# Half 0's expert products between W0's rows: each chunk's transfer holds W0, x and the expert tables

**Profiler page.** How to read it: one execution, slowest core, us unless ns; L and a number is a source line. 1 busy time by engine, 2 the same in 40 slices (tenths; PEclk the granted TensorE clock), 3 DMA queues, 4 the chain that set the end, 5 groups by cost and what they waited for, 6 DMA issues and landing times.

```text
span 66.4 us, 903 instructions
## 1 busy us (share of the span) xinstructions
PE 62.1 (94%) x308; PEld 50.4 (76%) x308; DVE 45.5 (69%) x100; ACT 27.9 (42%) x51; POOL 14.0 (21%) x30
## 2 busy tenths in 40 slices
PE   2989999999999999999999999999999999999930
PEld 1317577899999888788888888888888888888920
DVE  1039499779799999999996999999999530000000
ACT  5330778499934210530069508400003305944720
POOL 4000252988300294000009601300000000000000
PEclk9999999999999999999999999999999999999999
DMA  0799999999999999999993000000000000694462
GB/s 0 195 282 358 368 355 312 407 447 429 424 434 410 424 419 427 427 419 434 424 419 128 0 0 10 0 0 0 0 0 0 0 0 0 232 385 173 158 237 79
DMA packets 4179, 15.30 MB, mean 230 GB/s; under 512 B 720, under 2 KB 1104, under 8 KB 3152
## 3 DMA queue, kind: packets, MB, share of 16 engines
q1 hardware_dynamic: 4176, 15.26, 58.8%
HBM read 13.16 MB, written 2.10 MB: 230 GB/s over the span
## 4 chain that ended last, share of the span: by engine, by line
PE 83%; DMA 8%; ACT 3%; SPq 1%; issue 0%
PE bank L509 22%; PE bank L511 22%; PE bank L510 22%; PE bank L532 8%; DMA xw<-xw_t 8%; PE bank L534 3%; PE bank L578 2%; PE bank L586 1%; PE bank L582 1%; PE bank L541 1%; ACT act_hi L279 1%; ACT w_hi L311 1%; ACT xw L346 1%; SPq L195 1%; SPq L194 1%
## 5 line engine op out<-in xcount | busy, mean ns | idle before, releaser
L509 PE MATMUL bank<-act_hi,w_hi 128*128 128x512 f32 (+1 forms) x60 | 22.8, 380 | 0.0
L511 PE MATMUL bank<-act_hi,w_lo 128*128 128x512 f32 (+1 forms) x60 | 22.6, 376 | 0.0
L510 PE MATMUL bank<-act_lo,w_hi 128*128 128x512 f32 (+1 forms) x60 | 22.5, 376 | 0.0
L393 DVE SCALAR_TENSOR_TENSOR w<-wq,wcoef,w 128x512 f32<-128x512 int32 x32 | 21.8, 746 | 0.1
L509 PEld LDWEIGHTS bank<-act_hi,w_hi 128*128 128x128 f32 x60 | 11.3, 188 | 2.1
L511 PEld LDWEIGHTS bank<-act_hi,w_lo 128*128 128x128 f32 x60 | 11.3, 188 | 2.1
L510 PEld LDWEIGHTS bank<-act_lo,w_hi 128*128 128x128 f32 x60 | 11.3, 189 | 2.0
L346 ACT ACTIVATE xw<-bank,b 128x512 f32<-128x512 f32 (+1 forms) x9 | 5.7, 640 | 5.6 <-PE bank L511 5.6
L298 ACT CAST act_hi<-bank 128x512 fp32r<-128x512 f32 x8 | 4.6, 593 | 7.6 <-PE bank L511 7.3
L532 PE MATMUL bank<-ag_hl,act_hi 128*128 128x272 f32 x32 | 7.6, 334 | 0.0
L534 PE MATMUL bank<-ag_hl,act_lo 128*128 128x136 f32 x32 | 7.2, 226 | 0.0
(11 more groups left out here) (73 smaller groups left out, 64.7 us busy)
## 6 DMA issues: line engine op xcount, KB each, us to landing
wq<-wq_t SPq DMA_DIRECT2D x8, 1024.0 KB, 14.1
out_t<-xw SPq DMA_DIRECT2D x7, 256.0 KB, 2.1
xw<-xw_t SPq DMA_DIRECT2D x3, 512.0 KB, 6.3
x<-x_t SPq DMA_DIRECT2D x2, 512.0 KB, 7.7
w<-w_t SPq DMA_DIRECT2D x2, 512.0 KB, 13.1
agbe<-agbe_t SPq DMA_DIRECT2D x1, 528.0 KB, 8.3
xw<-xw_t SPq DMA_DIRECT2D x1, 320.0 KB, 3.5
out_t<-xw SPq DMA_DIRECT2D x2, 128.0 KB, 1.9
```

Source lines behind the costliest of these rows:

```text
L393: nc.vector.scalar_tensor_tensor(w1[:, q, c], wq[:, j % WQ_SLOTS, i % 2, c], wcoef[:, i:i + 1], w1[:, q, c], ALU.mult, ALU.add).then_inc(d ...
L509: nc.tensor.matmul(dst, w_hi, a_hi, start=first, stop=False)
L510: nc.tensor.matmul(dst, w_hi, a_lo, start=False, stop=False)
L511: return nc.tensor.matmul(dst, w_lo, a_hi, start=False, stop=last)
```

**Old kernel.**

- time, median of 3: 68.16 us (68.05 to 68.20)
- the profiled execution: 68.21 us, span 66.4 us
- TensorE (PE) busy: 62.1 us, 94% of the span
- VectorE (DVE) busy: 45.5 us, 69%
- ScalarE (ACT) busy: 27.9 us, 42%
- granted TensorE clock: full in every slice
- DMA: engines about fully busy from 5 to 35 us, at 339 to 438 GB/s
- waits of PE that the trace names: 1.2 us for `zeros`, 0.2 us for the first x
- one `x_low` subtraction on DVE (L361): 740 ns mean

**Reference program.**

```python
# x: (4*256 tokens, 512), E = 8 experts, R = 16
base   = x @ W.T
logits = x @ Wr.T + 5 * one_hot(language_id)
topw, topi = top_k(logits, 2)
gates  = scatter(softmax(topw), topi)                 # (tokens, 8)
h      = einsum('btd,erd->bter', x, A)                # 8 experts x 16
y      = x + base + 2 * einsum('bter,bte,eor->bto', h, gates, B)
# second layer
Wd  = weight + einsum('i,ijk->jk', scale * wscale, wq) + dot(scale, wzp)
b   = bias + einsum('i,ij->j', scale * bscale, bq) + dot(scale, wzp)
out = y + y @ Wd.T + b
```

**Change tried.** Chunk by chunk, one transfer now brings a row of `W0`, x of half 0 and `ag` (1,160 columns of four bytes a partition where there were 1,024); the separate transfer of `ag` and `be` goes, `be` comes after the second `wq` piece, and the two small tables are one transfer ahead of x of half 1. Half 0's expert products are made chunk by chunk ahead of that chunk's `W0` products (the four hi matmuls, then the four lo ones), so all four tiles end together after chunk 3; half 1's tiles follow, then `W0`'s chunk 3 as before. `W0` rows go by product (hi x hi for the four output blocks, hi x lo, lo x hi). The splits of `ag` are four small ones; the bank copies of tiles 0 and 1 come behind the shift of `w1` on ScalarE; the first transposes come one block of half 1 later on TensorE.

```diff
-            sp.dma_start(xwf[:, FIRST:2 * D], xwf_t[:, FIRST:2 * D]).then_inc(x0k0_in, 16)
-            sp.dma_start(xwf[:, 0:FIRST], xwf_t[:, 0:FIRST]).then_inc(w0k0_in, 16)
+            sp.dma_start(xw[:, 0, D:XW], xw_t[:, 0, D:XW]).then_inc(x0k0_in, 16)
+            sp.dma_start(xw[:, 0, 0:D], xw_t[:, 0, 0:D]).then_inc(w0k0_in, 16)
             for k in range(1, KC):
-                sp.dma_start(xw[:, k, :, :], xw_t[:, k, :, :]).then_inc(xw_in[k], 16)
-            sp.dma_start(agbe[:, :], agbe_t).then_inc(agbe_in, 16)
-            sp.dma_start(sf[:, :], small_f).then_inc(sf_in, 16)
-            sp.dma_start(si[:, :], small_i).then_inc(si_in, 16)
+                sp.dma_start(xw[:, k, :], xw_t[:, k, :]).then_inc(xw_in[k], 16)
+            sp.dma_start(small[:, :], small_t).then_inc(small_in, 16)
             for j in range(2):
                 sp.dma_start(x1[:, 2 * j:2 * j + 2, :], x1_t[:, 2 * j:2 * j + 2, :]).then_inc(x1_in[j], 16)
             for q in range(PAIRS):
                 sp.dma_start(w1[:, q, :], w1_t[:, q, :]).then_inc(w1_in[q], 16)
                 for j in range(q * QUADS, (q + 1) * QUADS):
                     load_wq(j)
+                    if j == 1:
+                        sp.dma_start(be[:, :], be_t).then_inc(be_in, 16)
...
                 split_x(0, k)
+                nc.scalar.copy(ag_hl[:, k, 0, :], ag[:, k, :]).then_inc(ag_hi_s, 1)
                 act.wait_ge(w0_diag, k)
-                nc.scalar.copy(w0_hi[:, k, :], xw[:, k, 0, :]).then_inc(w0_hi_s, 1)
-            act.wait_ge(agbe_in, 16)
-            nc.scalar.copy(ag_hl[:, :, 0, :], ag).then_inc(ag_hi_s, 1)
-            act.wait_ge(si_in, 16)
+                nc.scalar.copy(w0_hi[:, k, :], w0[:, k, :]).then_inc(w0_hi_s, 1)
+            act.wait_ge(small_in, 16)
             nc.scalar.copy(sif[:, :], si[:, :]).then_inc(sif_s, 1)
             for k in range(KC):
                 act.wait_ge(x1_in[k // 2], 16)
                 split_x(1, k)
-            nc.scalar.copy(be_hi[:, :], be).then_inc(be_hi_s, 1)
...
+            def ag_low(k):
+                nc.vector.tensor_tensor(ag_hl[:, k, 1, :], ag[:, k, :], ag_hl[:, k, 0, :].bitcast(fp32),
+                                        ALU.subtract).then_inc(ag_lo_s, 1)
 
             def w0_rows(k):
                 x_low(0, k)
+                dve.wait_ge(ag_hi_s, k)
+                ag_low(k)
                 dve.wait_ge(w0_hi_s, k)
                 w0_low(k)
 
...
             dve.wait_ge(x0k0_in, 16)
-            nc.vector.tensor_copy(w0_hi[:, 0, FIRST:D], xw[:, 0, 0, FIRST:D]).then_inc(w0_first_hi, 1)
-            dve.wait_ge(w0_first_hi, 1)
-            nc.vector.tensor_tensor(w0_lo[:, 0, FIRST:D], xw[:, 0, 0, FIRST:D], w0_hi[:, 0, FIRST:D].bitcast(fp32),
-                                    ALU.subtract).then_inc(w0_first_lo, 1)
+            nc.vector.tensor_copy(ag_hl[:, 0, 0, :], ag[:, 0, :]).then_inc(ag_first_hi, 1)
+            dve.wait_ge(ag_first_hi, 1)
+            ag_low(0)
             x_low(0, 0)
             dve.wait_ge(w0k0_in, 16)
-            nc.vector.tensor_copy(w0_hi[:, 0, P:FIRST], xw[:, 0, 0, P:FIRST]).then_inc(w0_first_hi, 1)
+            nc.vector.tensor_copy(w0_hi[:, 0, P:D], w0[:, 0, P:D]).then_inc(w0_first_hi, 1)
             dve.wait_ge(ident_s, 1)
-            link(nc.vector.tensor_tensor(xw[:, 0, 0, 0:P], xw[:, 0, 0, 0:P], ident[:, :], ALU.add))
-            nc.vector.tensor_copy(w0_hi[:, 0, 0:P], xw[:, 0, 0, 0:P]).then_inc(w0_first_hi, 1)
-            dve.wait_ge(w0_first_hi, 3)
-            nc.vector.tensor_tensor(w0_lo[:, 0, 0:FIRST], xw[:, 0, 0, 0:FIRST], w0_hi[:, 0, 0:FIRST].bitcast(fp32),
-                                    ALU.subtract).then_inc(w0_lo_s, 1)
+            link(nc.vector.tensor_tensor(w0[:, 0, 0:P], w0[:, 0, 0:P], ident[:, :], ALU.add))
+            nc.vector.tensor_copy(w0_hi[:, 0, 0:P], w0[:, 0, 0:P]).then_inc(w0_first_hi, 1)
+            dve.wait_ge(w0_first_hi, 2)
+            w0_low(0)
             w0_rows(1)
             w0_rows(2)
             w0_rows(3)
-            dve.wait_ge(ag_hi_s, 1)
-            nc.vector.tensor_tensor(ag_hl[:, :, 1, :], ag, ag_hl[:, :, 0, :].bitcast(fp32),
-                                    ALU.subtract).then_inc(ag_lo_s, 1)
+            language_bias()
             for k in range(KC):
                 x_low(1, k)
-            dve.wait_ge(be_hi_s, 1)
-            nc.vector.tensor_tensor(be_lo[:, :], be, be_hi[:, :].bitcast(fp32), ALU.subtract).then_inc(be_lo_s, 1)
-            language_bias()
...
             def l0_rows(k):
+
+                if k:
+                    pe.wait_ge(w0_hi_s, k)
+                for m in range(1, KC + 1):
+                    if k == 0:
+                        pe.wait_ge(w0_first_hi, 1 + m // KC)
+                    l0_product(w0_hi, act_hi, m % KC, k)
+                for m in range(KC):
+                    l0_product(w0_hi, act_lo, m, k)
                 pe.wait_ge(w0_lo_s, k + 1)
-                pe.wait_ge(x_lo, k + 1)
                 for m in range(KC):
-                    l0_step(0, m, k)
+                    l0_product(w0_lo, act_hi, m, k)
+
+            def l0_product(w, a, m, k):
+                nc.tensor.matmul(bank[L0_BANK[0][m]][:, :], w[:, k, m * P:(m + 1) * P], a[:, 0, k, :],
+                                 start=k == 0 and w is w0_hi and a is act_hi, stop=False)
 
             def lora_step(h, m):
                 mm3(bank[L0_BANK[h][m]][:, :], be_hi[:, m * P:(m + 1) * P], be_lo[:, m * P:(m + 1) * P],
                     hgT_hi[:, h, :], hgT_lo[:, h, :], False, True).then_inc(l0_mm, 1)
 
+            def expert_hi(n, k):
+                h, c = n // TPH, (n % TPH) * P
+                nc.tensor.matmul(bank[H_BANK[n]][:, 0:2 * AG], act_hi[:, h, k, c:c + P],
+                                 ag_hl[:, k, :, :].rearrange("p t c -> p (t c)"), start=k == 0, stop=False)
+
+            def expert_lo(n, k):
+                h, c = n // TPH, (n % TPH) * P
+                return nc.tensor.matmul(bank[H_BANK[n]][:, 0:AG], act_lo[:, h, k, c:c + P],
+                                        ag_hl[:, k, 0, :], start=False, stop=k == KC - 1)
+
+            def expert_rows(k):
+                pe.wait_ge(x_hi, k + 1)
+                pe.wait_ge(ag_lo_s, k + 1)
+                for n in range(TPH):
+                    expert_hi(n, k)
+                pe.wait_ge(x_lo, k + 1)
+                for n in range(TPH):
+                    last = expert_lo(n, k)
+                    if k == KC - 1:
+                        last.then_inc(tile_mm, 1)
+
             def experts(n):
-                if n >= 4:
-                    pe.wait_ge(hx_out, n - 3)
-                h, c = n // TPH, (n % TPH) * P
+                pe.wait_ge(hx_out, n - 3)
                 for k in range(KC):
-                    nc.tensor.matmul(bank[H_BANK[n]][:, 0:2 * AG], act_hi[:, h, k, c:c + P],
-                                     ag_hl[:, k, :, :].rearrange("p t c -> p (t c)"), start=k == 0, stop=False)
-                    last = nc.tensor.matmul(bank[H_BANK[n]][:, 0:AG], act_lo[:, h, k, c:c + P],
-                                            ag_hl[:, k, 0, :], start=False, stop=k == KC - 1)
+                    expert_hi(n, k)
+                    last = expert_lo(n, k)
                 last.then_inc(tile_mm, 1)
...
-            def first(w, m, a, start=False):
-                nc.tensor.matmul(bank[L0_BANK[0][m]][:, :], w[:, 0, m * P:(m + 1) * P], a[:, 0, 0, :],
-                                 start=start, stop=False)
-
-            pe.wait_ge(w0_first_hi, 1)
-            pe.wait_ge(x_hi, 1)
-            first(w0_hi, KC - 1, act_hi, True)
-            pe.wait_ge(w0_first_lo, 1)
-            first(w0_lo, KC - 1, act_hi)
-            pe.wait_ge(x_lo, 1)
-            first(w0_hi, KC - 1, act_lo)
-            pe.wait_ge(w0_first_hi, 2)
-            for m in (1, 2):
-                first(w0_hi, m, act_hi, True)
-                first(w0_hi, m, act_lo)
-            pe.wait_ge(w0_first_hi, 3)
-            first(w0_hi, 0, act_hi, True)
-            first(w0_hi, 0, act_lo)
-            pe.wait_ge(w0_lo_s, 1)
-            for m in range(KC - 1):
-                first(w0_lo, m, act_hi)
-
-            pe.wait_ge(w0_hi_s, 1)
-            pe.wait_ge(x_hi, 2)
-            for m in range(KC):
-                nc.tensor.matmul(bank[L0_BANK[0][m]][:, :], w0_hi[:, 1, m * P:(m + 1) * P], act_hi[:, 0, 1, :],
-                                 start=False, stop=False)
-            pe.wait_ge(x_lo, 2)
-            for m in range(KC):
-                nc.tensor.matmul(bank[L0_BANK[0][m]][:, :], w0_hi[:, 1, m * P:(m + 1) * P], act_lo[:, 0, 1, :],
-                                 start=False, stop=False)
-            pe.wait_ge(w0_lo_s, 2)
-            for m in range(KC):
-                nc.tensor.matmul(bank[L0_BANK[0][m]][:, :], w0_lo[:, 1, m * P:(m + 1) * P], act_hi[:, 0, 1, :],
-                                 start=False, stop=False)
-            l0_rows(2)
-            pe.wait_ge(ag_lo_s, 1)
```

(94 more changed lines are left out.)

**Estimate beforehand.** It took TensorE, busy for 94% of the span, to bound the kernel, and summed 68.16 + 0.05 (opening) + 0.2 to 0.3 (bank wait) to about 68.4 us, range 67.8 to 68.9.

**After the run.** The kernel now needs 2.1% more time.

The changed kernel takes 69.67 us (median; 69.37 to 69.94), the one before 68.23 us (68.05 to 68.45): ratio 1.021, interval 1.0175 to 1.0244, 1.44 us slower. Executions of one kernel here differ by over 1 us, and the ratios leave out those more than 1.5% above the fastest of their kernel, so the medians of all stand beside them. The profiled execution took 69.45 us with a span of 67.5 us, against 66.4 us before.

A forecast was written before the change was run, and what follows sets the result against it.

The forecast's parts named there:

- the route and the later transposes keep slack, and `be` arrives early enough: After the opening: the route, the moved transposes and `be`'s later transfer delay nothing; no size given, nothing in the sum.
- The bank wait: Ahead of tile 4, which needs tile 0's bank: a 0.27 us wait, about 0.1 to restart, costing some 0.3 us.
- The opening: TensorE's chunks 0 and 1: loses 0.5 to 0.9 us instead of 0.7, so no gain, estimated +0.05 us.
- the strongest rival: In the last follow-up, wider chunks cost most: still 0.8 us or more over the kernel before; no chance given.

**Why the prediction was wrong.**

It forecast 68.4 us, +0.2, because of one new wait; the measured time is 69.67 us, +1.44. The direction was right, the size was not, and the largest term was missing.

**The main cause.** The transposes of the gated expert products (`hg`) were moved behind one block of half 1's products, 2.7 us of TensorE's work. VectorE splits their result, and its queue holds six table additions behind that split and then `y_lo`, the lo part of half 0's first-layer result. Its first piece frees the bank in which half 1's last block is added up. In the changed kernel's trace that `y_lo` came 1.54 us later while TensorE was 0.54 us behind. TensorE waited 0.28 us for it and 0.16 us later for `w1`'s lo part, and lost 0.11 us more restarting after the second wait. From the first product with W0's chunk 3 to the last matmul's start it takes 41.89 us in the kernel before and 42.54 to 42.61 in all five traces with the late transposes, among them the one with `be`'s subtraction back in its old place. With the transposes alone put back it takes 42.02 us, and with `be` put back as well 41.87 to 41.93 (three traces). So the transposes are worth 0.52 to 0.59 us, and `be` some 0.1 us once they are back. By time, the transposes back alone took 68.71 us where the changed kernel took 69.48 and the kernel before 68.19; `be` back alone took 69.14 us and left both waits in its trace, since VectorE then stood 1.03 us waiting for the transposes instead of 0.45.

**The failed step: "the route and the later transposes keep slack, and `be` arrives early enough".** The prediction put this at nothing, with no row or number for it. It holds for the transposes' own inputs, for which TensorE did not wait. What mattered was further on: ScalarE's copy, VectorE's in-order queue, then the bank that `y_lo` frees. In the kernel before, VectorE's first `y_lo` ended at 35.26 us and TensorE wanted it at 36.03, so there were 0.77 us to give, and 1.0 us (1.54 - 0.54) was taken: the difference is about the first wait. The second half was true of the transfer and beside the point: `be`'s subtraction takes 0.69 us. It used to stand ahead of the route, where the changed kernel's VectorE idles for 0.85 us before its next input is there; behind the route it delays `y_lo`, but taken away alone it gave nothing, as the transposes held the queue.

**The bank wait: mechanism right, size 0.39 us instead of 0.27.** Half 0's tiles end together, and tile 4 waits for tile 0's bank copy. The gap was 0.39 to 0.40 us in each trace with grouped products, and it was gone (0.07 us from start to start) when chunk 3's expert products were made tile by tile. The forecast was 0.27 to the copy, 0.39 for it and 0.08 for the signal back, less 0.47 of four lo products. Measured: 0.26 (17.42 to 17.68 us), 0.39, 0.14 (18.07 to 18.21) and 0.40. No row stood behind the 0.08, and 0.47 was the pace of hi and lo products mixed. The restart, counted with 0.1, took 0.02 (a pair in 0.26 us, 18.21 to 18.47, for 0.24). The forecast's own 0.27 + 0.1 is 0.37, and it went into the sum as 0.2 to 0.3.

**The opening: no net cost, as forecast, but by luck.** TensorE lost 1.36 us there instead of 0.76 before, 0.60 more, and began 0.53 us earlier, since the first transfer had landed by 3.78 us instead of 4.27: net 0.07 us for a forecast of 0.05. The earlier start was in no step of the prediction. Chunk 1 at 7.71 us was at the late end of the 7.5 to 7.75 forecast, and the second group's start at 9.41 us at the end of 9.1 to 9.4; but these starts are 0.35 to 0.65 us behind the 8.75 us that it counted without waits, and not the 0.5 to 0.9 us that it wrote. Traces with the same first transfers put the first landing at 3.7 to 4.3 us and chunk 1's at 6.4 to 8.0, so one trace carries no term as fine as 0.05 us. By time the opening costs nothing: with chunk 3's expert products tile by tile and `be` and the transposes put back, wider chunks and all, the kernel took 68.10 us beside 68.19 before.

**The sum, closed as far as it goes.** In the traces of the two kernels the last matmul starts 1.20 us later (64.62 for 63.42 us): 0.71 behind W0's chunk 3, 0.39 at the bank, 0.1 in the opening. By time on one chip, the changed kernel took 69.48 us and the one with those three put back 68.10: 1.38 us. Its trace gives back 0.65 us of VectorE's lateness and 0.29 of the bank gap (0.1 stayed), 0.94 in all. The remaining 0.4 us isn't shown as a gap of its own. Chunk 1 landed at 7.7 and 7.9 us in the changed kernel's two traces and at 7.3 in the one with the three put back, but at 8.0 in the one with only `be` back, which has the same order of transfers; whether it is chance stays open. That 13% more bytes are the main cause, the strongest rival, is ruled out by the 68.10 us, which has all of them; leaving the tables' bytes of chunks 1 to 3 out besides gave no more (68.35 us beside 68.41 before). With these bytes alone left out the kernel took 68.97 us beside 68.41, so a cost of theirs while the other terms stand is not ruled out.

**What to carry to other kernels.**

When an instruction moves within one engine's order, follow its result through every in-order queue behind it until it comes back to the engine that bounds the kernel, and compare that slack (here 0.77 us) with the shift (here 1.0 us net). The result may be wanted as a free bank and not as an operand: look at who reads a bank last. Work taken off a queue gives nothing if the queue then waits for something later: undo the candidates one at a time before blaming one. Work that makes several tiles end together turns a hidden bank copy into a wait of signal plus copy (0.39 us here); finishing the last step tile by tile took away 0.29 to 0.39 us of it.

**What the runs showed of the hardware.**

- Landing times of queued transfers are not a property of the kernel. The first 324 KB landed between 3.7 and 4.3 us and chunk 1's 580 KB between 6.4 and 8.0 us in kernels that issue them alike, and whole executions of one kernel differ by 1.5 us (68.14 to 69.66 us, chunk 3's expert products tile by tile) and more (67.84 to 70.20 us, the kernel before).
- After a wait TensorE's next product starts 0.34 us after the first one instead of 0.23 us (52.90 to 53.24 us in the changed kernel, 51.84 to 52.07 before), so this wait cost 0.11 us more than its length. Behind four small transposes the step is nearly as long without a wait (36.03 to 36.35 us before, 36.85 to 37.19 after the wait), so that wait cost little beyond its length.
- A stream of 512-column products of these split float32 factors starts every 0.227 us at full granted clock. The Trainium skill, page "TensorE: Matmul & The Clock Gate", section "Step-by-step: what each phase is for", gives about 216 ns for a gap of 512 columns; here it was 5% more, and the measured figure was the one to count with.
- Handing a bank from TensorE over ScalarE back to TensorE took 0.79 us from the start of the tile's last product: 0.26 to the copy's start, 0.39 for the copy (128 x 272 float32), 0.14 to the next product.
- Expert products in groups (four of 272 columns, then four of 136: 0.50 to 0.51 and 0.39 to 0.40 us) take 0.90 us where four alternating pairs take 0.95 (0.237 us a pair).
